# The last graph attention of a one-core network: masks on the edge counts and factors summed by TensorE, in place of an exponential for every pair

**Trace summary.** How to read it: one execution, slowest core, us unless ns; L and a number is a source line. 1 busy time by engine, 2 the same in 40 slices (tenths; PEclk the granted TensorE clock), 3 DMA queues, 4 the chain that set the end, 5 groups by cost and what they waited for, 6 DMA issues and landing times. The chain is left out here.

```text
span 743.8 us, 8292 instructions
## 1 busy us (share of the span) xinstructions
PE 575.0 (77%) x2465; PEld 346.0 (47%) x2465; DVE 501.3 (67%) x1240; ACT 379.0 (51%) x570; POOL 276.7 (37%) x218
## 2 busy tenths in 40 slices
PE   4665679999997579573997764899595997988881
PEld 1555557777775467252443433434344334731110
DVE  2782576777676573478864885754396984949986
ACT  3102657788885363171545862471131336759851
POOL 4999166788886200111003961500102671000000
PEclk9998689999999689877899786797597897579995
DMA  3442000000000330221100003000200000000000
GB/s 101 111 135 53 1 1 1 0 2 1 0 1 0 84 35 1 62 99 56 33 1 0 2 2 86 0 1 1 67 0 28 1 1 8 1 0 0 0 0 15
DMA packets 18516, 18.44 MB, mean 25 GB/s; under 512 B 10954, under 2 KB 14347, under 8 KB 18088
## 3 DMA queue, kind: packets, MB, share of 16 engines
q1 hardware_dynamic: 18472, 17.93, 9.2%
HBM read 17.02 MB, written 0.26 MB: 23 GB/s over the span
## 5 line engine op out<-in xcount | busy, mean ns | idle before, releaser
L646 POOL TENSOR_TENSOR l0f_hid_lo<-l0f_hid,l0f_hid_hi 114x512 fp32r<-114x512 f32 (+1 forms) x75 | 98.0, 1316 | 48.4 <-ACT l0f_hid_hi L728 47.6
L824 DVE TENSOR_TENSOR l0f_hid<-l0f_silu,PS 114x512 f32<-114x512 f32 x96 | 65.6, 686 | 41.6 <-ACT l0f_silu L745 40.5
L682 PE MATMUL PS<-l0f_xs,l0w_hi 128*114 128x512 f32 x192 | 78.4, 408 | 0.0
L682 PE MATMUL PS<-l0f_xs,l0w_lo 128*114 128x512 f32 x192 | 77.3, 403 | 0.0
L745 ACT ACTIVATE l0f_silu<-PS 114x512 f32<-114x512 f32 x96 | 57.7, 602 | 31.6 <-PE PS L682 30.7
L2537 PE MATMUL PS<-l3f_ring,l3f_slots 128*32 128x512 f32 x128 | 54.9, 648 | 13.0 <-DVE l3f_ring L2618 13.0
L728 ACT CAST l0f_hid_hi<-l0f_hid 114x512 fp32r<-114x512 f32 x96 | 59.1, 616 | 2.9 <-DVE l0f_hid L824 2.3
L1331 POOL TENSOR_TENSOR l2c_den<-l2c_far,l2c_den 128x1024 f32<-128x1024 f32 x16 | 37.3, 2364 | 51.6 <-ACT l2c_den L1489 51.6
L2618 DVE SCALAR_TENSOR_TENSOR l3f_ring<-l3f_ring,l_countT 128x1024 f32<-128x1024 f32 x32 | 39.0, 1225 | 10.5 <-ACT l3f_ring L2568 10.5
L2564 ACT ACTIVATE l3f_ring<-l3r_plain,l3r_neg 128x1024 f32<-128x1024 f32 x32 | 36.0, 1134 | 12.0 <-PE PS L2537 11.9
L2612 DVE SCALAR_TENSOR_TENSOR l3f_ring<-l3f_slope,l3r_low,l3f_ring 128x1024 f32<-128x1024 f32 x32 | 40.9, 1284 | 0.4 <-ACT l3f_ring L2564 0.4
(11 more groups left out here) (576 smaller groups left out, 1301.7 us busy)
## 6 DMA issues: line engine op xcount, KB each, us to landing
l0w_raw<-in_l_w SPq DMA_DIRECT2D x32, 170.5 KB, 3.1
l3k_edge<-in_edges SPq DMA_DIRECT2D x2, 1024.0 KB
l2c_wqkv<-in_l_wqkv SPq DMA_DIRECT2D x3, 384.0 KB, 4.7
l0w_w<-in_l_w SPq DMA_DIRECT2D x8, 142.5 KB
l2f_raw<-in_l_w SPq DMA_DIRECT2D x2, 512.0 KB, 5.6
l1c_pos_w<-in_l_pos_w SPq DMA_DIRECT2D x1, 784.0 KB, 5.1
l1c_vrow<-l1c_vimg SPq DMA_DIRECT2D x7, 88.0 KB, 3.6
l1f_raw<-in_l_w SPq DMA_DIRECT2D x2, 256.0 KB
```

What stands on the lines that cost most here:

```text
L646: g.tensor_tensor(hid_lo[0:k, q % HIDS, :], hid[0:k, q % HIDS, :], hid_hi[0:k, q % HIDS, :], ALU.subtract).then_inc(S("low_pool"), 1)
L682: last = t.matmul(m.PS[0:k, (one, two)[z], :], half[:, e, z, a:a + k], xs[:, h * HALF:(h + 1) * HALF], start=(half is ew.hi), stop=(half i ...
L824: v.tensor_tensor(hid[0:k, at % HIDS, :], silu[0:k, at % RING0, :], m.PS[0:k, two, :], ALU.mult).then_inc(S("free"), 1)
```

**Timings so far.**

- median of 3 runs: 746.05 us (742.27 to 746.83)
- the profiled execution: span 743.8 us, from its first instruction to its last; no other time of it is given
- busy: PE 575.0, PEld 346.0, DVE 501.3, ACT 379.0, POOL 276.7 us
- mean granted clock of PE: 0.856 of full speed

**Task.**

```python
h = (x_flat @ W_gat).reshape(M, HEADS, NUM_EXPERTS)      # 4 heads, 4 experts
...
a_src = (h * att_src).sum(-1)
a_dst = (h * att_dst).sum(-1)
e = jax.nn.leaky_relu(a_src[src] + a_dst[dst], negative_slope=0.2)
e_max = jax.ops.segment_max(e, dst, num_segments=M)
ee = jnp.exp(e - e_max[dst])
denom = jax.ops.segment_sum(ee, dst, num_segments=M)
alpha = ee / (denom[dst] + 1e-16)
msg = h[src] * alpha[:, :, None]
agg = jax.ops.segment_sum(msg, dst, num_segments=M).reshape(M, HEADS * NUM_EXPERTS) + b_gat
scores = _layernorm(agg, ln_gamma, ln_beta).reshape(M, HEADS, NUM_EXPERTS).mean(1)
...
    hh = jax.nn.gelu(x @ W1[ei] + b1[ei], approximate=False)
    out = out + g[..., None] * (hh @ W2[ei] + b2[ei])    # the two best experts
```

**Change tried.** One block, `l3_graph`, replaces the two. It uses that the exponential of a sum is a product: on each branch of the leaky relu, a source's share and a destination's share separate. Which branch holds is a comparison, so a pair needs only a mask on its count. Source terms are cut into groups of 336, and a group into three spans of 112; there are as many passes as groups are needed (`groups`). For each pass POOL and ACT make the factors, 4 pieces a source (three spans of the upper branch, one of the lower), and POOL multiplies them into `V`, 20 columns for a block and head. Per block and head the mask times the counts goes to a buffer: for three heads DVE does that in one instruction, for the fourth ACT makes the step in two passes and POOL multiplies it with the counts. PE sums `V` against the buffers, four heads in four column strips, and `Vc` (lower branch) against the bare counts. After the pass DVE joins the pieces with their scales.

The work between the segments is rearranged: two expert matmuls ahead of the segments and six among them, the destination terms turned and widened among them (4 x 512, f32), and the experts' outputs among and after the last ones. The link passes, the loop over windows and the second block's opening are gone. The end, from the division on, is as before.

```diff
+SPAN, SPANS, LIFT = 112.0, 3, 40.0
+PIECES = SPANS + 1
+REACH = SPAN * SPANS
...
 @block.gpsimd
...
-                    g.tensor_scalar(link[:, s, half], countT[:, s, half], 1.0, None, ALU.min).then_inc(S("link"), 1)
...
+            with g.Fori(0, G) as i:
+                g.wait_ge(S("acc"), NB * i + 2)
...
+                for p in range(PIECES):
+                    step.go_on(g.tensor_scalar(under[:, :, p], flat(below), tops[:, p:p + 1], None, ALU.is_le))
...
+                g.wait_ge(S("exp"), i + 1)
+                step.go_on(g.tensor_tensor(factor[:], factor[:], inside[:], ALU.mult))
+                settled(i, 9)
+                step.go_on(g.tensor_tensor(V[:, :, :, 0:PIECES * (E3 + 1)].rearrange("p n h (w e) -> p (n h) w e", w=PIECES),
...
+                step.go_on(g.tensor_copy(Vc[:, :, 0:HEADS3 * (E3 + 1)].rearrange("p n (h e) -> p n h e", h=HEADS3),
...
+                step.go_on(g.tensor_tensor(shift[:, :, 0:PIECES], wide(flat(far)), by_piece(upper[:]), ALU.add))
...
+                for b in range(NB):
+                    g.wait_ge(S("step"), NB * i + (b + 1))
+                    g.tensor_tensor(buffer(b, HEADS3 - 1), buffer(b, HEADS3 - 1), countT[:, b, :], ALU.mult).then_inc(S("last_masked"), 1)
...
 @block.vector
...
-                do(v.tensor_scalar(reach[:, HEADS3:], reach[:, HEADS3:], 1.0 / WINDOW, 0.5, ALU.mult, ALU.add))
+                do(v.tensor_scalar(reach[:, HEADS3:], reach[:, HEADS3:], 1.0 / REACH, 0.51, ALU.mult, ALU.add))
...
-            between = {1: heads, 2: widest, 3: first_window}
+            between = {0: heads, 1: widest, 2: range_of}
...
+            with v.Fori(0, G) as i:
...
+                for b in range(NB):
+                    v.wait_ge(S("count"), 2 * (b + 1))
+                    v.wait_ge(S("acc"), NB * i + (b + 1))
+                    for h in range(HEADS3 - 1):
+                        v.scalar_tensor_tensor(out=buffer(b, h), in0=rows[:, h, :], scalar=ad[:, b, h:h + 1], in1=countT[:, b, :],
+                                               op0=ALU.is_lt, op1=ALU.mult).then_inc(S("masked"), 1)
+                v.wait_ge(S("acc"), NB * i + (NB + 2))
+                v.tensor_copy(aggT[:, HALF:T], m.PS[:, 1, :]).then_inc(S("aggT1"), 1)
...
 @block.tensor
...
+            t.sem_inc(S("acc"), 2)
...
+                if s == 2:
+                    widen()
+                    up(6)
+                    up(7)
+                if s == 3:
+                    for q in range(4):
+                        row(q)
...
+                if s == 5:
+                    for j in range(2):
+                        down(j)
...
+                if s == 7:
+                    for j in range(4, 8):
+                        down(j)
...
+            up(0)
+            up(1)
             for s in range(SEGS):
                 segment(s)
-                if s in after:
-                    after[s]()
-                for q in UPS_AT.get(s, ()):
-                    up(q)
-            for q in LATE_UPS:
-                up(q)
+                between(s)
...
+                t.wait_ge(S("factors"), 16 * i + 11)
+                for b in range(NB):
+                    for q in range(4):
+                        last = t.matmul(m.PS[QUAD * q:QUAD * (q + 1), 2, 0:2 * P], Vc[:, b, :], quarter(b, q),
+                                        start=False, stop=True, tile_position=(0, QUAD * q), **flags)
...
+                    t.wait_ge(S("masked"), (HEADS3 - 1) * NB * i + (HEADS3 - 1) * (b + 1))
+                    t.wait_ge(S("last_masked"), NB * i + (b + 1))
+                    for f in range(2):
+                        for h in range(HEADS3):
+                            last = t.matmul(m.PS[QUAD * h:QUAD * (h + 1), f, :], V[:, b, h, :], buffer(b, h)[:, f * HALF:(f + 1) * HALF],
+                                            start=False, stop=True, tile_position=(0, QUAD * h), **flags)
+                    last.then_inc(S("acc"), 1)
...
 @block.scalar
...
+                a.wait_ge(S("raised"), i + 1)
+                a.activation(factor[:], factor[:], ACT.Exp, bias=lift[:]).then_inc(S("exp"), 1)
+                for b in range(NB):
+                    a.wait_ge(S("acc"), NB * i + (b + 1))
+                    a.activation(buffer(b, HEADS3 - 1), rows[:, HEADS3 - 1, :], ACT.Sign, bias=ad[:, b, HEADS3 - 1:HEADS3], scale=-1.0).then_inc(S("sign"), 1)
+                    a.wait_ge(S("sign"), NB * i + (b + 1))
+                    a.activation(buffer(b, HEADS3 - 1), buffer(b, HEADS3 - 1), ACT.Relu).then_inc(S("step"), 1)
```

More of the change, by code:

```diff
@@ L2143, in l3_edges @@
[L2143 to L2148, removed]
+        base, least, reach, groups = sb("base", [P, HEADS3]), sb("least", [P, HEADS3]), sb("reach", [P, HEADS3 + 1]), sb("groups", [P, 1], I32)
@@ L2281, in _ @@
                 draw_any()
[L2282 to L2293, removed]
-                v.tensor_scalar(summed[:], sums, float(np.exp(-LIFT - 6.0)), None, ALU.max).then_inc(S("summed"), 1)
-                v.wait_ge(S("log"), i + 1)
-                step(v, v.scalar_tensor_tensor(out=log[:], in0=log[:], scalar=1.0 / SHRINK, in1=none[:], op0=ALU.mult, op1=ALU.add))
-                step(v, v.tensor_tensor(log[:], log[:], by_head(base[:]), ALU.add))
-                step(v, v.scalar_tensor_tensor(out=r.top[:], in0=log[:], scalar=SLACK - LIFT / SHRINK, in1=r.top[:], op0=ALU.add, op1=ALU.max))
-                step(v, v.tensor_scalar(base[:], base[:], WINDOW, None, ALU.subtract))
-                below_base(step)
@@ new lines, in _ @@
+            mean8, var8, dev8, rdev8 = (m.stat[:, j, :] for j in range(4))
+            do(v.tensor_reduce(mean8, agg[:], AX.X, ALU.add))
+            do(v.tensor_scalar(mean8, mean8, 1.0 / HF3, None, ALU.mult))
+            do(v.tensor_tensor(agg[:], agg[:], over(mean8, full), ALU.subtract))
+            do(v.tensor_tensor(sq[:], agg[:], agg[:], ALU.mult))
+            do(v.tensor_reduce(var8, sq[:], AX.X, ALU.add))
+            v.tensor_scalar(var8, var8, 1.0 / HF3, 1e-5, ALU.mult, ALU.add).then_inc(S("var"), 1)
@@ new lines, in down @@
+            def down(j):
+                k = j // 4
+                if j == 0:
+                    t.wait_ge(S("down_w"), 32)
+                    t.wait_ge(S("one"), 1)
+                    t.wait_ge(S("row_copied"), 2 * HEADS3)
+                if j % 4 == 0:
+                    t.wait_ge(S("gelu"), 4 + 4 * k)
+                if j % 2 == 0:
+                    for n in range(2):
+                        t.matmul(m.PS[:, 6 - 2 * k + (j % 4) // 2, n * E3 * C:(n + 1) * E3 * C], one[:], b2[:].rearrange("o e c -> o (e c)"),
+                                 start=(n == 0), stop=False, **flags)
+                for e in range(E3):
+                    q = UPS.index((k, e))
+                    last = t.matmul(expert(k)[:, j % 4, e, :], hid[:, q, (j % 4) * P:(j % 4 + 1) * P], w2[:, e, :], start=False,
+                                    stop=(j % 2 == 1 and e == E3 - 1), **flags)
+                if j % 4 == 3:
+                    last.then_inc(S("experts"), 1)
@@ L2369, in _ @@
-            t.wait_ge(S("last_link"), 2)
-            with t.Fori(0, W) as i:
-                t.wait_ge(S("share"), i + 1)
-                for j in range(NB):
-                    for k in range(NB):
-                        last = t.matmul(m.PS[:, 0, j * HEADS3:(j + 1) * HEADS3], link[:, k, j * P:(j + 1) * P], share[:, k, :],
-                                        start=(k == 0), stop=(k == NB - 1))
-                last.then_inc(S("linked"), 1)
+                between(s)
+            t.wait_ge(S("groups_set"), 1)
@@ new lines, in lead, with widened @@
+            def lead():
+                for k in range(2):
+                    a.wait_ge(S("lead_turned"), k + 1)
+                    a.copy(adT[:, k * HALF:(k + 1) * HALF], m.PS[0:HEADS3, 6 + k, :]).then_inc(S("leadT"), 1)
+            def widened(q):
+                h, f = q // 2, q % 2
+                a.wait_ge(S("row_wide"), q + 1)
+                a.copy(rows[:, h, f * HALF:(f + 1) * HALF], m.PS[:, wide_bank(q), :]).then_inc(S("row_copied"), 1)
+            gelu(0)
+            gelu(1)
@@ L2394, in _ @@
+            take(0)
+            lead()
+            gelu(2)
+            gelu(3)
+            take(1)
+            gelu(4)
+            gelu(5)
+            take(2)
+            gelu(6)
+            gelu(7)
+            take(3)
+            for q in range(4):
+                widened(q)
+            take(4)
+            for q in range(4, 8):
+                widened(q)
+            for s in range(5, SEGS):
                 take(s)
-                for q in UPS_AT.get(s, ()):
-                    gelu(q)
```

606 lines of the change are left out of this document (284 added, 322 removed).

**Forecast.** PE was taken to bound the edge stage, DVE the loop. Terms 630.3 + 7.5 + 42.8 + 1.8 + 6.5 + 18.3 gave 707.2 against 743.8, 36.6 less; from 746.05 that made 709.4 us, range 693 to 722.

**After the run.** Faster: a run takes 3.5% less time than it did.

The changed kernel takes 717.39 us (median of 4 runs, 716.79 to 722.47), the kernel before on the same chip 745.04 us (742.27 to 746.83). The ratio is 0.9651, with a 95% interval from 0.961 to 0.9692. The time lies in the predicted range, 8 us above the predicted 709.4. The profiled execution has a span of 715.8 us, where the sum came to 707.2.

A forecast was written before the change was run, and what follows sets the result against it.

The forecast's parts named there:

- edge stage: Edge counts up to the last segment, bound by PE: 17.0 us added, ending at 630.3, bounds 14 to 21.
- join of the pieces: In scoring, behind the loop: 16 small new DVE instructions, ACT's exponential and handovers, 6.5 us.
- the rest: End of the kernel behind the join, 725.5 to 743.8 before: 18.3 us, unchanged.
- item (4): Edge stage: eight widened rows in two groups of four, 2 x 3.7 = 7.4 us on PE.
- item (1): Edge stage: two expert matmuls ahead of segment 0, about 3.4 us; segment 0 then after the clock's rise, so +1.9.
- Exclusion: Loop: DVE's masks and POOL's multiply wait for each other, whole instruction by whole instruction; 6.0 us a block; chance 0.70.
- rival (a): Loop: DVE and POOL don't exclude each other; some 14.5 us less, 694.9; chance 0.18.
- two inputs on both sides: Loop: DVE's mask and POOL's multiply both read two SBUF tensors, so one waits for the other.
- POOL's chain: From the last segment to POOL's first masked multiply: ACT's exponential, then POOL's factors and shifts; 7.5 us, bounds 5.5 to 11.
- rival (b): Loop: PE binds, two strips overlapping at 1.2 GHz, run 737.7; clock alone 3.7 a block for 1.9, 4 us; chance 0.08.
- group loop: The new loop over source groups runs once; rival (d), running twice, about 770 us, chance 0.01.
- taking back of 1.0: Edge stage: 1.0 us off the 18.0 sum, as PE's 3.8 us of waits for one-hot tiles shrink.

The follow-up runs named there:

- ups behind segment 0: The changed kernel with the first two expert matmuls and their GELUs moved from ahead of segment 0 to behind it; ratio 0.9685 to the kernel before.
- all four edits: Changed kernel plus four heads on DVE, rows padded to 128, first two expert matmuls behind segment 0, exponential early with last expert blocks behind the loop; 693.49 us.
- DVE alone: The changed kernel with all four heads masked by DVE, without ACT's passes and POOL's multiplies in the loop; ratio 0.9575 to the kernel before.
- one input on POOL: The changed kernel with POOL's fourth-head multiply by the counts replaced by a multiply by the constant 1; 708.38 us.
- one input on DVE: The changed kernel with DVE's three masks a block only comparing, not multiplying by the counts; one run, span end 132.2 us behind the first tile.
- padded rows: The changed kernel with destination terms and picking matrix zero-padded from 4 to 128 partitions for the row matmuls; ratio 0.9559 to the kernel before.

**Why the prediction was right in its course and 8 us short.**

By the prediction's own steps, predicted and measured (us):

| step | predicted | measured |
|---|---|---|
| first one-hot tile, before 571.98 | no change | +0.9 |
| added to the edge stage | 17.0 | 23.9 |
| last counts to POOL's first multiply | 7.5 | 7.48 |
| from there to the last sum | 42.8 | 43.5 |
| copies and transposes | 1.8 | 1.83 |
| join of the pieces | 6.5 | 6.75 |
| the rest | 18.3 | 18.04 |

**The edge stage is the term that was mis-sized**, by 6.9 of the 8.6 us that the span missed. I counted the instructions well, but priced all but the first two matmuls at the high clock, and bounded the term at 21, with nothing in it for a clock that falls in the middle of the stage. In item (4), the rows, "2 x 3.7" became 3.75 + 5.12, and behind them stood what the item did not price: 4.44 and 4.33 us for products of 2.75, and 1.03 for an identity of 0.60. That is 1.4 + 1.7 + 1.6 + 0.4 = 5.1 us. In item (1), segment 0 was to run "after that rise, so +1.9"; but with the two expert matmuls ahead of it the rise came later too. The granted clock was still 0.50 from 580 to 584 us, where it had been 0.96 (0.84 with the ups behind segment 0). The identity of segment 0 still took 1.04, and its counts came 12.7 us behind the first tile in place of 9.5: +3.2, 1.3 more than priced. Why the rise came later was not tried. (The "about 3.4" for the two matmuls should by the earlier trace rows, doubled, have been 3.7; 3.76 was measured.) The two items make 6.4 of the 6.9. The test is the kernel with all four edits: with a clock of 0.94 to 1.00 from 576 us on, its edge stage is 16.6 us longer than that of before, against 17.0 computed.

**Exclusion** was the right case, 5.8 us a block against 6.0, and rival (a) is out: DVE alone needs 1.20 a mask, beside POOL 1.91. In its trace the long masks end 1.1 us behind POOL's multiply, so one waits for the other whole instruction by whole instruction, as the prediction said. The reason that it gave, two inputs on both sides, was half right: with one input on POOL most of the hold goes, with one input on DVE it stays. That the loop came within 0.7 us of its 42.8 is in part luck: the six blocks took 34.7 in place of 36.0, but the start took 6.1 in place of 4.7, because DVE's third block waited for PE's first one at the low clock, and the end 2.7 in place of 2.1.

**POOL's chain** was on the path, and so was the order behind it; with the chain and the expert blocks both moved, the first block came 4.2 us earlier. That 7.5 met 7.48 is luck in the parts: ACT took 2.9 in place of 2.7, POOL's multiplies and copy 2.4 in place of 3.0, its shifts 2.2 in place of 1.8. **PE** did not pace the blocks: one took 1.92 us at the high clock, as computed, and 3.64 at the low one in three of eight, the price that rival (b) gave for the clock alone; but for the start of the loop it hid behind DVE and POOL. The group loop ran once. The taking back of 1.0 for one-hot tiles was of the right kind: PE's weight loads waited 1.7 us for them in place of 3.8.

**What to carry to other kernels.**

Price matmuls by what the clock does behind them, not by their own time alone: two groups that use few rows of the array took 7.5 us by their own price and 5.1 more in dips, and padding them with zeros cost PE nothing here. Before sharing a loop between DVE and a POOL operation of two inputs, add their times instead of taking the greater; here POOL's share of the masks was worth less than none, 5.8 us a block against 4.8 on DVE alone. And try edits together when one may undo what another needs: the four alone gave 11.7 us in sum, together 22.9.

**What the runs showed of the hardware that was not expected.**

A clock at its upper level fell to the 1.2 GHz level behind f32 matmuls of 512 columns in which 4 rows worked, with PE busy 3.62 of 4 us; with zeros in the other 124 rows it held. In two kernels without any change there (padded rows, ups behind segment 0) it fell behind the first expert pair, in segment 6, and in the others it did not; why is open.

DVE's compare of 1024 columns with one SBUF input takes 0.68 us against 1.21 for the mask with two. POOL's multiply by a constant takes 2.75 us against 2.34 for its multiply of two tensors: on POOL the one-input form was the slower one. The first lets most of DVE's masks run beside it, the second holds DVE off for its whole length.
